# An attention and expert block: context turned round with split probabilities, row maxima as a broadcast stationary operand, VectorE's order changed, the norm moved off VectorE

## What was changed

- The context is computed with the probabilities stationary and the values moving. The fp32 probabilities are split into two fp16 halves (high by ScalarE, low by GpSimd), the values too, and each of the ten blocks of a head takes three fp16 passes with 65, 64 and 65 moving columns. The 65th column is ones and gives the sum.
- The result lies in rows by query. VectorE takes the reciprocals of the sums and multiplies; every pair of heads is then transposed by four fp32 transposes into bank 0 and split from there by ScalarE and VectorE.
- The row maxima enter the key-by-query scores as a stationary tile that repeats one column 128 times, against a moving negative diagonal, in ten pieces of 128 columns. ScalarE's diagonals are gone; the diagonal score blocks share one bank.
- VectorE works on the accumulators of the bank pair first and takes all four maxima of a head after that; the second norm goes to GpSimd, its modulation and high half to ScalarE.
- TensorE runs the context after the projection instead of before the second pair of score tiles. The mask is one instruction over four blocks.

```diff
-WOFF = [0, 512, 896, 1152]
+ROFF = [512, 896, 1152]
 PW = 1280
+VW = D + 2
...
+def turned_by(h):
+    return 2 * (h // HG) - (1 if h % HG < 2 else 0)
...
+def row_scores(qt):
+    if qt < 2:
+        return bank[1][:, qt * P:(2 * qt + 1) * P]
+    return bank[qt - 2][:, 0:(qt + 1) * P]
+def block_at(kt, qt):
+    return kt * P if kt == qt else ROFF[kt] + (qt - kt - 1) * P
...
         def scores_qk(b, h, qt):
             par, i = (h // HG) % 2, h % HG
+            hh = H * b + h
             if i == 0 and qt == 0:
                 pe.wait_ge(q_stacked, STACK * (G * b + h // HG + 1))
                 pe.wait_ge(k_stacked, STACK * (G * b + h // HG + 1))
-            ready(pe, max_done, TT * (H * b + h) + qt - 1)
-            nc.tensor.matmul(bank[qt % 2][:, 0:(qt + 1) * P], q_stack[:, par, i, 0, qt * P:(qt + 1) * P],
+            if qt == 0:
+                ready(pe, max_done, TT * hh)
+            if qt == 2:
+                ready(pe, ctx_split, CC * b + turned_by(h - 1))
+            if qt == 3:
+                pe.wait_ge(max_done, TT * hh + 2)
+            to = row_scores(qt)
+            nc.tensor.matmul(to, q_stack[:, par, i, 0, qt * P:(qt + 1) * P],
                              k_stack[:, par, i, 0:(qt + 1) * P], start=True, stop=False)
-            nc.tensor.matmul(bank[qt % 2][:, qt * P:(qt + 1) * P], ident_unit[:], max_mask[:],
+            nc.tensor.matmul(to[:, qt * P:], ident_unit[:], max_mask[:],
                              start=False, stop=True).then_inc(s_full, 1)
-        def scores_kq(b, h, kt):
+        def scores_kq(b, h):
             par, i = (h // HG) % 2, h % HG
             hh = H * b + h
...
+            def lower(to, qt, stop):
+                cap = row_cap[:, h % 2, qt:qt + 1].to_broadcast([P, P])
+                return nc.tensor.matmul(to, cap, neg_unit[:], start=False, stop=stop)
+            ready(pe, exp_done, 3 * (hh - 1) + 1)
+            for kt in range(TT):
+                rows = slice(kt * P, (kt + 1) * P)
+                for part in range(2):
+                    nc.tensor.matmul(bank[2][:, rows], k_stack[:, par, i, rows], q_stack[:, par, i, part, rows],
+                                     start=kt == 0 and part == 0, stop=False)
+            pe.wait_ge(cap_done, hh + 1)
+            for qt in range(TT):
+                last = lower(bank[2][:, qt * P:(qt + 1) * P], qt, qt == TT - 1)
+            last.then_inc(st_full, 1)
+            for kt in range(TT - 1):
+                rows = slice(kt * P, (kt + 1) * P)
+                later = slice((kt + 1) * P, S)
+                at = 0 if kt == 0 else ROFF[kt] - ROFF[1]
+                to = bank[3 if kt == 0 else 4][:, at:at + (3 - kt) * P]
+                if kt < 2:
+                    ready(pe, exp_done, 3 * (hh - 1) + 2 + kt)
+                for part in range(2):
+                    nc.tensor.matmul(to, k_stack[:, par, i, rows], q_stack[:, par, i, part, later],
+                                     start=part == 0, stop=False)
+                for qt in range(kt + 1, TT):
+                    last = lower(to[:, (qt - kt - 1) * P:(qt - kt) * P], qt, qt == TT - 1)
+                if kt != 1:
+                    last.then_inc(st_full, 1)
         def context(b, h):
             par, i = (h // HG) % 2, h % HG
             hh = H * b + h
-            pe.wait_ge(mask_done, hh + 1)
+            pe.wait_ge(p_hi_done, 2 * hh + 2)
+            pe.wait_ge(p_lo_done, hh + 1)
             if i == 0:
                 pe.wait_ge(pair_free, values_turn(b, h // HG) + 1)
             ready(pe, ctx_done, hh)
             for kt in range(TT):
-                last = nc.tensor.matmul(bank[5][:, kt * P:], v32[:, par, kt * HG + i, :],
-                                        p32[:, h % 2, WOFF[kt]:WOFF[kt] + S - kt * P],
-                                        start=kt == 0, stop=kt == TT - 1)
+                vh, vl = v_hi[:, par, kt * HG + i, 0:D + 1], v_lo[:, par, kt * HG + i, :]
+                for p_part, values, first in ((p_hi, vh, True), (p_hi, vl, False), (p_lo, vh, False)):
+                    for qt in range(kt, TT):
+                        at = block_at(kt, qt)
+                        last = nc.tensor.matmul(bank[5][:, qt * VW:qt * VW + values.shape[1]], p_part[:, h % 2, at:at + P],
+                                                values, start=first and qt == 0,
+                                               stop=kt == TT - 1 and p_part is p_lo)
             last.then_inc(pv_full, 1)
+        def context_columns(b, h, t):
+            pe.wait_ge(ctx_done, H * b + h + 1)
+            pe.wait_ge(max_done, t)
+            for tt in range(TT):
+                last = nc.tensor.transpose(bank[0][:, tt * P:(tt + 1) * P], ctx_rows[:, (h // 2) % 2, tt, :], ident32[:])
+            last.then_inc(ct_full, 1)
...
+                if h % HG == 0 and (not first or h):
+                    context_columns(*earlier(b, h, 3), TT * (H * b + h) + 3)
                 if more:
                     scores_qk(b, h + 1, 0)
                     scores_qk(b, h + 1, 1)
-                for kt in range(TT):
-                    scores_kq(b, h, kt)
-                if not first or h >= 1:
-                    context(*before(b, h))
+                scores_kq(b, h)
...
+                if not first or h >= 1:
+                    context(*earlier(b, h, 1))
+                if h % HG == 1 and (not first or h >= HG):
+                    context_columns(*earlier(b, h, 2), TT * (H * b + h + 1) + 3)
...
+        def cap(b, h):
+            hh = H * b + h
+            dve.wait_ge(max_done, TT * hh + TT)
+            nc.vector.tensor_scalar(row_cap[:, h % 2, :], row_max[:, h % 2, :], 1.0 / MAX_UNIT, None,
+                                    ALU.mult).then_inc(cap_done, 1)
...
-        def values(b, n, t, banks=pair):
+        def values_lo(b, n, t, banks=pair):
             dve.wait_ge(pair_full, t + 1)
-            ready(dve, pv_full, H * b + HG * (n - 1))
             for half in range(2):
-                for eo in range(2):
-                    last = nc.vector.tensor_scalar(value_part(v32, n % 2, half, eo), value_source(banks, half, eo),
-                                                   V_SHIFT, None, ALU.mult)
+                dve.wait_ge(v_hi_done, 2 * (G * b + n) + half + 1)
+                last = nc.vector.scalar_tensor_tensor(value_rows(v_lo, n % 2, half), value_source(banks, half), V_SHIFT,
+                                                      value_rows(v_hi, n % 2, half), ALU.mult, ALU.subtract)
             last.then_inc(pair_free, 1)
         def finish_context(b, h):
             hh = H * b + h
-            mine = slice(0, D) if h % 2 == 0 else slice(D, P)
+            sums = bank[5][:, 0:TT * VW].rearrange("p (t n) -> p t n", n=VW)
+            dve.wait_ge(pv_full, hh + 1)
+            nc.vector.reciprocal(inv_sum[:, h % 2], sums[:, :, D:D + 1]).then_inc(inv_done, 1)
             if h % 2 == 0:
...
+                ready(dve, ct_full, CC * b + h // 2 - 1)
+            dve.wait_ge(inv_done, hh + 1)
+            nc.vector.tensor_tensor(ctx_rows[:, (h // 2) % 2, :, (h % 2) * D:(h % 2 + 1) * D], sums[:, :, 0:D],
+                                    inv_sum[:, h % 2].to_broadcast([P, TT, D]), ALU.mult).then_inc(ctx_done, 1)
+        def context_lo(b, h):
+            hi, lo = (flat(z[:, bass.ds(b % 2, 1), h // 2, :]) for z in (ctx_hi, ctx_lo))
+            dve.wait_ge(ctx_part, CC * b + h // 2 + 1)
+            nc.vector.tensor_tensor(lo, bank[0][:], hi, ALU.subtract).then_inc(ctx_split, 1)
...
+        def modulated_lo(b):
+            dve.wait_ge(hhi_done, b + 1)
+            hi, lo = (flat(z[:, bass.ds(b, 1), :, :].rearrange("p b k s -> p b (k s)")) for z in (hT_hi, hT_lo))
+            nc.vector.tensor_tensor(lo, flat(h32), hi, ALU.subtract).then_inc(hlo_done, 1)
...
-                    maxima(b, h + 1, (0, 1))
                 if h % HG == 0:
                     if not first and g in (1, 2):
-                        residual(b - 1, g - 1, turn(b, h - 1), (pair[g - 1][:, 0:C], pair[g - 1][:, C:]))
-                    if not first and g == 3:
-                        modulate(b - 1, turn(b, h - 1), rope_no(b, g if last else g + 1, K) + 1)
+                        gated(b - 1, g - 1, turn(b, h - 1), (pair[g - 1][:, 0:C], pair[g - 1][:, C:]))
                 elif h % HG == 1:
                     if not last or g + 1 < G:
-                        values(b, g + 1, turn(b, h - 1))
+                        values_lo(b, g + 1, turn(b, h - 1))
                 elif last and g + 2 >= G:
                     pass
                 elif h % HG == 2:
                     rotate(b, g + 2, Q, turn(b, h - 1))
                 else:
                     rotate(b, g + 2, K, turn(b, h - 1))
+                if h % 2 == 0 and (not first or h >= HG):
+                    context_lo(*earlier(b, h, 3))
                 if more:
-                    maxima(b, h + 1, (2, 3))
-                if not first or h >= 1:
```

(140 more changed lines are left out.)

102 lines of the change are left out of this document (33 added, 69 removed).

## The computation

```python
def attn(x, wqkv, wo):                      # H, D = 16, 64; called with 8 x 512 x 256
    qkv = einsum('bsh,hf->bsf', x, wqkv).reshape(b, s, 3, H, D)
    q, k, v = qkv[:, :, 0], qkv[:, :, 1], qkv[:, :, 2]
    q, k = rope(q, pos), rope(k, pos)
    logits = einsum('bqhd,bkhd->bhqk', q / sqrt(D), k)
    probs = softmax(logits + causal)
    ctx = einsum('bhqk,bkhd->bqhd', probs, v).reshape(b, s, H * D)
    return einsum('bsf,fh->bsh', ctx, wo)

def ffn(x, Wg, Wu, Wd):                     # 8 experts, 256 -> 1024 -> 256
    return sum((silu(x @ wg) * (x @ wu)) @ wd for wg, wu, wd in zip(Wg, Wu, Wd))

mod = silu(c) @ wmod                        # sa, ca, ga, sb, cb, gb; ga, gb kept away from 0
x = x + ga * attn(layernorm(x) * (1 + ca) + sa, wqkv, wo)
x = x + gb * ffn(layernorm(x) * (1 + cb) + sb, Wg, Wu, Wd)
```

## Where the time went without the edit

| | before |
|---|---|
| time, median of 3 runs | 3183.36 us (3176.86 to 3187.63) |
| the profiled execution | 3177.96 us, span 3176.2 us |
| granted TensorE clock, mean | 0.979 |
| PE busy | 3003.0 us (95%) |
| PEld busy | 1566.1 us (49%) |
| DVE busy | 1969.1 us (62%) |
| ACT busy | 993.8 us (31%) |
| POOL busy | 772.0 us (24%) |

### Its profile

How to read it: one execution, slowest core, us unless ns; L and a number is a source line. 1 busy time by engine, 2 the same in 40 slices (tenths; PEclk the granted TensorE clock), 3 DMA queues, 4 the chain that set the end, 5 groups by cost and what they waited for, 6 DMA issues and landing times.

```text
span 3176.2 us, 44712 instructions
## 1 busy us (share of the span) xinstructions
PE 3003.0 (95%) x15376; PEld 1566.1 (49%) x15376; DVE 1969.1 (62%) x3474; ACT 993.8 (31%) x1782; POOL 772.0 (24%) x1193
## 2 busy tenths in 40 slices
PE   3799999999999769999999999999999999999999
PEld 3456666566566534444444444444444444444444
DVE  7666776776666556656555656655655665665565
ACT  3465656656555511111111111111111111111112
POOL 3254544444444211201111111110210210120110
PEclk8899999999999979999999999999999999999999
DMA  3333323232323220010010010010010010000002
GB/s 132 100 95 85 105 82 107 80 106 74 107 85 96 87 100 0 0 41 0 0 41 1 0 40 1 0 40 2 0 40 1 0 40 1 0 6 35 0 0 93
DMA packets 93150, 144.68 MB, mean 46 GB/s; under 512 B 6352, under 2 KB 54480, under 8 KB 92880
## 3 DMA queue, kind: packets, MB, share of 16 engines
q1 hardware_dynamic: 93008, 142.64, 14.6%
HBM read 100.67 MB, written 41.94 MB: 45 GB/s over the span
## 4 chain that ended last, share of the span: by engine, by line
PE 63%; issue 0%; DVE 0%; DVEq 0%; ACT 0%; ACTq 0%
PE bank L76 21%; PE bank L77 21%; PE bank L78 21%; DVE x_all L1307 0%; PE bank L1183 0%; DVEq L1090 0%; ACT yT L1210 0%; DVE acc L1233 0%; DVEq L1302 0%; DVEq L1307 0%; ACT silu_t L1195 0%; ACTq L1200 0%; DVEq L1304 0%; ACT L1193 0%; ACTq L1210 0%
## 5 line engine op out<-in xcount | busy, mean ns | idle before, releaser
L1220 DVE SCALAR_TENSOR_TENSOR mid<-bank,mid_scale,silu_t 128x512 f32<-128x512 f32 x512 | 384.1, 750 | 781.2 <-PE bank L78 781.2
L1191 ACT ACTIVATE silu_t<-bank,g_unscale 128x512 f32<-128x512 f32 x512 | 352.6, 689 | 1644.9 <-PE bank L78 1644.9
L743 DVE TENSOR_REDUCE row_max<-bank 128x1 f32<-128x128 f32 (+3 forms) x512 | 227.7, 485 | 300.9 <-PE bank L628 298.8
L76 PE MATMUL bank<-hT_hi,w_even 128*128 (+1 forms) x1024 | 390.2, 381 | 14.9 <-ACT silu_t L1195 8.3
L1225 DVE TENSOR_TENSOR mid_lo<-mid,mid_hi 128x512 f16<-128x512 f32 x512 | 384.1, 750 | 17.6
L77 PE MATMUL bank<-hT_lo,w_even 128*128 (+1 forms) x1024 | 390.2, 381 | 0.0
L78 PE MATMUL bank<-hT_hi,w_even 128*128 (+1 forms) x1024 | 390.1, 381 | 0.0
L76 PE MATMUL bank<-hT_hi,w_odd 128*128 (+1 forms) x1024 | 388.1, 379 | 0.0
L77 PE MATMUL bank<-hT_lo,w_odd 128*128 (+1 forms) x1024 | 388.1, 379 | 0.0
L78 PE MATMUL bank<-hT_hi,w_odd 128*128 (+1 forms) x1024 | 388.1, 379 | 0.0
L657 PE MATMUL bank<-p,v 128*128 128x512 f32 (+3 forms) x1024 | 310.8, 447 | 12.9 <-POOL p L1016 12.9
(11 more groups left out here) (175 smaller groups left out, 4726.6 us busy)
## 6 DMA issues: line engine op xcount, KB each, us to landing
rows<-qk_split SPq DMA_DIRECT2D x64, 512.0 KB, 3.0
w_even<-rows SPq DMA_DIRECT2D x128, 256.0 KB, 4.4
w_even<-rows SPq DMA_DIRECT2D x128, 128.0 KB, 2.6
w_f<-wg SPq DMA_DIRECT2D x10, 1024.0 KB, 5.0
w_f<-wu SPq DMA_DIRECT2D x10, 1024.0 KB, 7.1
w_f<-wd SPq DMA_DIRECT2D x10, 1024.0 KB, 9.6
x_all<-x SPq DMA_DIRECT2D x8, 512.0 KB, 9.0
x_t<-x SPq DMA_DIRECT2D x8, 512.0 KB, 5.9
```

Of the source, the lines that this page charges most:

```text
L76: nc.tensor.matmul(out, s[0], m[0], start=first, stop=False)
L743: nc.vector.tensor_reduce(row_max[:, h % 2, qt:qt + 1], bank[qt % 2][:, 0:(qt + 1) * P], AX.X, ALU.max).then_inc(max_done, 1)
L1191: nc.scalar.activation(silu_t[:, j % RING], g_bank[j % 2][:], ACT.Silu, scale=g_unscale[:, p:p + 1]).then_inc(silu_done, 1)
L1220: nc.vector.scalar_tensor_tensor(mid32[:, j % 2], u_bank[j % 2][:], mid_scale[:, p:p + 1], silu_t[:, j % RING], ALU.mult, ALU.mult).then_i ...
```

## Expected

TensorE was taken to bound attention, 284.9 of 300 us busy, with a ScalarE-GpSimd loop limiting the gain. A head falling from 7.85 to 7.5 us saves 0.35 x 128 = 45 us: 3183 - 45 = 3138 us, range 3060 to 3220.

## Measured

Slower: a run takes 2.1% more time than it did.

| | before | after |
|---|---|---|
| time, median of 4 runs | 3184.16 us (3176.86 to 3187.63) | 3249.34 us (3243.66 to 3251.94) |
| span of the profiled execution | 3176.2 us | 3241.9 us |
| granted TensorE clock, mean | 0.979 | 0.957 |
| PE / POOL busy | 3003.0 / 772.0 us | 2924.5 / 1079.6 us |

The ratio is 1.0206, with a 95% interval of 1.0194 to 1.0219: 65 us slower. TensorE is busy 78 us less, and the kernel takes 65 us more.

What follows compares the result with a forecast made beforehand.

Steps and rivals of the forecast that it cites:

- the step that failed: Attention, per head: 7.5 us instead of 7.85, TensorE waiting for the rest; 0.35 x 128 heads saves 45 us.
- TensorE's own work: Attention context per head: from 2.2 us to 0.8 to 1.6, taken as 1.2; TensorE alone would save 0.8 us per head.
- the loop of ScalarE and GpSimd: Attention, per head: exponents wait for GpSimd's mask behind its low half; parts 6.0 us, plus 1.5 for rotary work and copies.
- called not the bound: VectorE in attention: busy 203 of 300 us before, said to lose more work than it gets; no saving priced.
- The norm off VectorE: Second norm leaves VectorE, which was said to lose more work than it gets; no size of its own given.
- The prediction's way to the other side: Attention: loop and GpSimd's uneven work take 8.3 us per head, giving about 3240 us; chance of slower 0.25.

## Afterwards

### Why the prediction was wrong

**The outcome and its main causes.** Forecast were 3138 us, 45 less than before; measured were 3249, 65 more. Two costs that each come once per batch explain most of the slowdown. First, TensorE's jump back to the head of its batch loop, where it waits for its own instructions: TensorE now stands still for 9.0 us on average, five times. With the loop's code moved by 24 instructions and nothing else the kernel took 3218.8 us, 30.6 us less. Second, the norm on GpSimd and its modulation on ScalarE: put back on VectorE alone the kernel took 3216.4 us, 33.0 less. Both together took 3193.1 us, 1.0026 of the time before (1.0016 to 1.0037): 56 of the 65 us. The gain of 45 us that was forecast did not appear even then; the step that failed tells why.

**Right: TensorE's own work.** The context was priced at 0.8 to 1.6 us per head and taken as 1.2, from 2.2 before; the trace shows 0.9. In the stretch from 150 to 1080 us TensorE was busy 885.4 us before and 769.8 us after (with fewer heads in it); the loss is in its waits, 44.5 us before and 150.1 after.

**Right in kind: the loop of ScalarE and GpSimd.** The prediction said that ScalarE, waiting for GpSimd's mask before the next exponents, would hold TensorE. ScalarE waited 259 us for the mask between 150 and 1140 us (90 times). The parts were priced at 6.0 us; the trace gives 1.63 + 0.84 + 1.64 + 0.64 + 0.63 = 5.4 us, the mask being half as dear. Where the loop reaches TensorE, it does so through bank 0, which the prediction didn't see: 22.2 of the 150.1 us of waits. PE, POOL, ACT and DVE of the changed kernel on the timeline at the start of head 12:

```profile
600.97 1.64 POOL L1083 TENSOR_TENSOR p_lo<-p,p_hi 128x768 f16<-128x768 f32 x1
...
602.57 0.63 POOL L1088 TENSOR_SCALAR_AFFINE_SELECT p<-p 128x512 f32<-128x512 f32 x1
...
603.23 0.63 ACT L1003 ACTIVATE p_hi<-p 128x512 f16<-128x512 f32 x1 [5.78 <-POOL p L1088]
...
603.77 1.04 ACT L1031 ACTIVATE qk_split<-rot 128x1024 f16<-128x1024 f32 x1
...
604.72 0.58 ACT L1026 ACTIVATE ctx_hi<-bank 128x512 f32 x1
...
605.45 0.69 DVE L849 TENSOR_TENSOR ctx_lo<-bank,ctx_hi 128x512 f32 x1 [6.50 <-ACT ctx_hi L1026]
606.20 0.34 PE L645 MATMUL bank<-w_even 128*128 128x384 f16 x1 [1.54 <-DVE ctx_lo L849]
```

Read from the top: low half, mask, high half of the diagonal, rotary copy, high half of the context, its low half, and only then TensorE's third score tile. It is a chain through four engines. VectorE, called not the bound, is busy 572 of the 930 us and yet ends 86 of the 150 us of waits (context rows 36.5, row maxima 27.5, low halves of the context 22.2).

**The step that failed.** It was "A head then takes 7.5 us, TensorE waiting for the rest, and the saving is 0.35 x 128 = 45 us". It multiplied one average head by 128 and had no term for what stands once in a batch or once in the kernel. The average head itself was priced well: over the twelve heads of a batch outside 10 to 12 and 15 an iteration fell from 7.80 to 7.38 us, 0.42 less where 0.35 was forecast. (That the loop is what keeps it from more was not tested by itself.) Missing were the jump (9.0 us x 5 = 45 us of gaps), heads 10 to 12, which got 5.2 us longer together in each batch once GpSimd had the norm and ScalarE the modulation, and the end of the stage, 19.5 us longer from the last head's first score tile to the experts.

With jump and norm undone the kernel was still 55 us above the forecast, for terms of the same kind: the end of the stage was still 15.5 us longer than before, the way through the jump 5.0 us, and head 12 2.3 us, while the other 14 heads gained 0.40 us each. At head 12 of that kernel TensorE waits for VectorE, which has the modulation back in front of the context's low half:

```profile
583.02 2.40 DVE L900 TENSOR_TENSOR hT_lo<-rot_part,hT_hi 128x512 f32 x1
...
585.35 0.68 DVE L851 TENSOR_TENSOR ctx_lo<-bank,ctx_hi 128x512 f32 x1
...
586.08 0.34 PE L645 MATMUL bank<-w_even 128*128 128x384 f16 x1 [4.79 <-DVE ctx_lo L851]
```

So "The norm off VectorE" was counted as relief for an engine that isn't the bound, but its place in the order costs once per batch on either side: 4.8 us of TensorE's wait here, 1.5 us at the same place with the modulation on ScalarE, and more elsewhere.

**Near by luck.** The prediction's way to the other side gave about 3240 us, close to the 3249 measured. It came from a loop of 8.3 us in every head, with GpSimd slower beside VectorE. GpSimd's old work took 2126 ns where it had taken 2165, and an ordinary head got shorter. The number was near, the mechanism was not this one.

**Why the jump costs next to nothing before.** The branch itself takes 3.4 to 3.8 us in the kernel before. There TensorE still works off what is queued: its last matmul ends 0.2 to 0.7 us before the branch is done. Now the last thing before the jump is the context, 30 matmuls in 0.9 us, so hardly anything covers the branch (3.6 to 5.5 us). A second wait is added: instructions arrive in pieces of 16,384 bytes, after three instructions at the loop's head nothing ran for 3.9 to 5.8 us, and a second piece landed in that time. With the code moved by 24 instructions there was no such wait. The loop begins near the end of a piece by accident: it depends on how many instructions stand ahead of it.

**The end of the stage.** In the last three heads GpSimd also reduces the maxima of the expert weights; the reduction shows as 0.39 us with 5.8 us before it and 7 us behind it in which GpSimd starts nothing. Before, only the mask stood behind it. Now a low half does. Waits on PE, 1140 to 1230 us of the changed kernel, and 1090 to 1160 us of the kernel before:

```profile
PE bank L700 <- POOL p_lo L1095: 30.9, 3, 13.9
PE bank L732 <- POOL xhat L1105: 16.1, 1, 16.1
```

```profile
PE bank L657 <- POOL p L1016: 12.9, 2, 12.5
PE bank L681 <- DVE xhat L821: 9.2, 1, 9.2
```

The waits behind the low half and the mask differ by 18 us, those behind the norm by 7. The 7 belong to the norm: with it put back on VectorE that wait was 9.2 us again, and the stretch from the last head's first score tile to the end of attention was 6 us shorter. The 18 were only read from the trace; no run took them away alone.

**What was given back.** The expert stage, whose code is untouched, got 9.7 us shorter (2012.3 to 2002.6 us). Its two jumps had left TensorE idle for 3.61 and 3.04 us; behind the changed attention code both gaps are gone, and the stage has 7.6 us at the lower clock in place of 13.8. Up to its first matmul the kernel lost 75.4 us, and 75.4 - 9.7 is the difference of the spans, 65.7. The forecast had nothing for the expert stage.

**The clock.** The five gaps at the jump are each followed by 3.6 to 5.2 us at the lower of the two levels, 1.2 GHz, and most of the changed kernel's gaps of about 2 us by some too; its gap of 3.52 us at 1045.6 us is not. Windows of the changed kernel around the gaps of 2.24 and 2.48 us at head 11 (the clock is the third number from the end):

```profile
594.00:597.00 3.00, 1.32 (x10) 0.97 (x10) 2.89 (x7) 2.54 (x5) 2.25 (x3) 0.96 0.00 0
597.00:600.00 3.00, 0.90 (x18) 0.93 (x19) 1.92 (x3) 0.45 (x1) 2.86 (x3) 0.50 0.24 89
600.00:603.00 3.00, 3.00 (x34) 2.88 (x32) 0.00 (x0) 0.00 (x0) 3.00 (x3) 0.50 0.44 116
```

TensorE is idle for over half of the first window and of the second, and the last two run at 0.50, the last with TensorE fully busy. Between the first score tile of the first head and that of the last the clock's records give 165 us at the lower level, against 42 us before and 121 us with the loop's code moved and the norm back on VectorE. The waits thus cost more than their length.

### What to carry to other kernels

Price a change not only per iteration: ask what stands once per batch or once per kernel, in which engine's order it lands, and what that engine owes the bottleneck right behind it. The busy share of an engine doesn't tell what work taken off it is worth: it is worth what the bound waits for behind it, and it costs when it lands in front of something that the bound waits for. On a long loop look at the engine's jump back: here it was nearly free as long as work was queued behind which the branch can hide, and a row "issue" ahead of the loop's first instruction tells that it isn't.

### What the runs showed of the hardware

- A backward branch of TensorE's sequencer took 3.4 to 5.8 us in every kernel with the loop: 3.4 to 4.1 us with one fetch of 16,384 bytes of 0.9 to 1.4 us in it, 5.2 to 5.8 us in the four cases with two that overlapped, of 1.3 to 2.1 us. The same branch took 0.08 us where it wasn't taken. The Trainium skill, Advanced Engine Details and Errata, section Control Flow Timing, gives about 108 ns for a compare-and-branch; the branch that wasn't taken is near it, and for the jumps back the measurement decides.
- A fp16 matmul of 64 or 65 columns with a load of its own held TensorE 30 ns, one of 128 columns 55 ns. The row maxima as a stationary tile that repeats one column are no dearer: they run at 55 to 57 ns each, at the full clock.
- An untouched stage changed by 9.7 us of 2012 behind changed code, with two idle gaps of 3.61 and 3.04 us at its jumps gone. Behind the kernel before with only TensorE's batch loop written out it changed by 6.7 us, and the same gaps were 1.66 and 1.13 us.
